# Which heads give VectorE a third mask, and when the low row is copied, in a graph-attention kernel

**Trace summary.** How to read it: one execution, slowest core, us unless ns; L and a number is a source line. 1 busy time by engine, 2 the same in 40 slices (tenths; PEclk the granted TensorE clock), 3 DMA queues, 4 the chain that set the end, 5 groups by cost and what they waited for, 6 DMA issues and landing times.

```text
span 1725.1 us, 13619 instructions
## 1 busy us (share of the span) xinstructions
PE 1382.1 (80%) x3984; PEld 670.1 (39%) x3984; DVE 1430.5 (83%) x2091; ACT 1109.4 (64%) x1749; POOL 663.7 (38%) x487
## 2 busy tenths in 40 slices
PE   6999989987999560777899999769796005998998
PEld 3444445533444230453344444334452002444443
DVE  6655666459999999993999999999959996989874
ACT  3301224359999999944899999998346004777762
POOL 0000002106666647400566666640000006999960
PEclk9999999999999875889999999879889557999999
DMA  7601232010021000000200010403024102112111
GB/s 291 248 0 67 101 125 92 30 38 1 0 67 67 17 1 0 1 0 0 83 17 34 34 51 17 156 1 124 27 101 150 48 16 67 65 49 82 50 36 65
DMA packets 30175, 104.38 MB, mean 61 GB/s; under 512 B 4976, under 2 KB 5872, under 8 KB 29976
## 3 DMA queue, kind: packets, MB, share of 16 engines
q1 hardware_dynamic: 30104, 103.56, 17.0%
HBM read 97.69 MB, written 5.86 MB: 60 GB/s over the span
## 4 chain that ended last, share of the span: by engine, by line
DVE 37%; PE 36%; issue 11%; POOL 8%; ACT 7%; DMA 1%; SPq 0%; ACTq 0%; DVEq 0%; POOLq 0%
PE ps L1403 10%; DVE ps L1114 8%; POOL arena L466 7%; DVE arena L1114 7%; DVE arena L1304 7%; PE ps L1430 5%; PE ps L1477 4%; DVE ps L1226 2%; PE ps L1731 2%; PE ps L1636 2%; PE ps L1499 2%; PE ps L1538 2%; PE ps L1447 2%; DVE arena L1219 1%; DVE arena L1228 1%
## 5 line engine op out<-in xcount | busy, mean ns | idle before, releaser
L1403 PE MATMUL ps<-arena 128*128 128x512 f32 x858 | 379.4, 599 | 9.0 <-ACT arena L650 7.2
L457 POOL TENSOR_SCALAR arena<-arena 128x1 f32<-128x1 f32 x192 | 182.7, 952 | 260.0 <-ACT arena L572 258.5
L572 ACT ACTIVATE arena<-arena 128x1354 bf16<-128x1354 f32 x192 | 273.5, 1424 | 8.4 <-POOL arena L451 2.4
L1114 DVE SCALAR_TENSOR_TENSOR ps<-arena 128x1354 f32<-128x1354 f32 x168 | 273.9, 1630 | 0.6
L1114 DVE SCALAR_TENSOR_TENSOR arena<-arena 128x1354 bf16<-128x1354 f32 x168 | 272.6, 1623 | 0.4
L580 ACT ACTIVATE arena<-arena 128x1354 bf16<-128x1354 f32 x192 | 270.8, 1410 | 0.0
L1403 PEld LDWEIGHTS ps<-arena 128*128 128x128 f32 x858 | 164.0, 192 | 212.5 <-issue 200.6
L458 POOL TENSOR_SCALAR arena<-arena 128x1 f32<-128x1 f32 x192 | 235.8, 1228 | 18.6
L1731 PE MATMUL ps<-arena 128*128 128x512 f32 x528 | 209.4, 555 | 34.9 <-ACT arena L842 20.0
L466 POOL TENSOR_TENSOR arena<-arena 128x1354 f32<-128x1354 f32 x68 | 219.8, 3265 | 13.8 <-DVE arena L1366 13.8
L1499 PE MATMUL ps<-arena 128*128 128x512 f32 (+2 forms) x568 | 189.5, 485 | 16.0 <-ACT arena L658 8.7
(11 more groups left out here) (195 smaller groups left out, 1924.1 us busy)
## 6 DMA issues: line engine op xcount, KB each, us to landing
arena<-adjT_blocks SPq DMA_DIRECT2D x44, 704.0 KB, 4.0
arena<-score_rows SPq DMA_DIRECT2D x24, 677.0 KB, 4.1
arena<-adj_rows SPq DMA_DIRECT2D x22, 704.0 KB, 5.1
arena<-adjT_rows SPq DMA_DIRECT2D x22, 704.0 KB, 5.4
arena<-L_gnn_U SPq DMA_DIRECT2D x4, 1024.0 KB, 9.3
x_spill<-arena SPq DMA_DIRECT2D x1, 2816.0 KB, 9.1
arena<-x_spill SPq DMA_DIRECT2D x1, 2816.0 KB, 11.2
arena<-x SPq DMA_DIRECT2D x1, 2048.0 KB, 11.0
```

The source lines that it names most:

```text
L457: step(e.tensor_scalar(ge[:, c], signs[:, c], float(N), mid[:, c], ALU.add, ALU.mult))
L572: e.activation(ACT_SCRATCH[0], E[:, t, :], ACT.Sign, bias=mid[:, t:t + 1], accum_out=signs[:, t:t + 1]).then_inc(S["act_sum"], 1)
L1114: e.scalar_tensor_tensor(out=OWN_SCRATCH[passes[0] % 2], in0=E[:, t, :], scalar=mid[:, t:t + 1], in1=E[:, t, :], op0=ALU.is_gt, op1=ALU.mu ...
L1403: last = e.matmul(acc, lhs[:, k, :], rhs[:, k, :], start=(k == 0), stop=(k == NT - 1 and not last_open))
```

**Timings so far.**

| what | value |
|---|---|
| time before, median of three runs | 1730.52 us (1728.57 to 1731.0) |
| the profiled execution's own time | 1726.97 us |
| its span in the profile | 1725.1 us |
| VectorE busy | 1430.5 us (83% of the span) |
| TensorE busy | 1382.1 us (80%) |
| ScalarE busy | 1109.4 us (64%) |
| GpSimd busy | 663.7 us (38%) |
| the masks in GpSimd (line 466) | 219.8 us in 68 additions, first at 1439.2 us, last at 1661.8 us |

**Computes.**

```python
Wh = jnp.einsum('nf,hfd->hnd', x, W)
e_src = jnp.einsum('hnd,hd->hn', Wh, a1)
e_dst = jnp.einsum('hnd,hd->hn', Wh, a2)
e = jax.nn.leaky_relu(e_src[:, :, None] + e_dst[:, None, :], ALPHA)
e = jnp.where(adj[None] > 0, e, NEG)
att = jax.nn.softmax(e, axis=-1)
h = jnp.einsum('hnm,hmd->hnd', att, Wh)
h = jax.nn.elu(h)
```

**Patch.** The lists of tiles whose mask VectorE adds change places: even heads (0, 2, 4, 6) have three such tiles, 2, 5 and 9, and odd heads two, 3 and 9. GpSimd adds the mask to the other tiles. The copy of the next head's low row stands in ScalarE's order behind the exponential of tile 7 and no longer behind that of tile 8.

```diff
-    BY_VECTOR = ((3, 9), (2, 5, 9)) * (HEADS // 2)
+    BY_VECTOR = ((2, 5, 9), (3, 9)) * (HEADS // 2)
     BY_POOL = [[k for k in range(NT) if k not in mine] for mine in BY_VECTOR]
...
                     if k == 3 and h >= 3 and b:
                         elu(h // 2 - 1)
-                    if k == 8 and h < HEADS - 1:
+                    if k == 7 and h < HEADS - 1:
                         keep_low(h + 1)
```

**Estimate beforehand.** GpSimd was taken to pace the heads: 1.5 + 2 x 0.58 + 1.07 us gave 3.7 us less up to the last head, with the end unmoved. Forecast 1726.8 us, range 1723.5 to 1730.2.

**After the run.** Run time stayed within half a per cent, down by 0.28%.

The changed kernel takes 1723.11 us (median of 8 runs, 1722.53 to 1726.97), the kernel before 1728.22 us (median of 8 runs, 1727.17 to 1731.0, the three of before among them). The ratio is 0.9972, with an interval of 0.9961 to 0.9983: faster, by 0.28%, beyond the interval.

A forecast was written before the change was run, and what follows sets the result against it.

The forecast's parts named there:

- GpSimd's pace decides: In the heads, GpSimd sets the pace; the gain can only be its idle time and the head in which work lies.
- The forecast for a pair of heads: An even and an odd head together: 57.42 us before, 56.84 us after, 0.58 less.
- the even head, put at 26.92 us: Even head after the change: three masks on VectorE without division, 12.26 + 1.15 + 13.51 = 26.92 us.
- the odd one, put at 29.92: Odd head after the change: 27.22 us and two holds of GpSimd of 1.35 us, 29.92 us.
- The first head's 1.4 us less: First head, which has no copies to wait for: 1.4 us less.
- The wait that was to stay in even heads: GpSimd's 1.15 us in even heads: tile 6 waits for tile 2's slot, whose exponential stands behind the previous head's copies.
- The gain up to the end of the heads: To the last head's start: 1.5 + 2 x 0.58 + 1.07 for the seventh head, 3.7 us in all.
- The way to a slower time that was named: Early low copy holds ScalarE until tile 10 is written, delaying odd heads' exponentials 1.5 us; even heads' wait doubles: 1733 us.
- The second half: Part of the slower case, in even heads: GpSimd's wait doubles.
- The step that failed: Absolute time of the whole changed kernel, predicted at 1726.8 us with the change giving 3.7 us less.
- The lower end: Lower end of the whole kernel's predicted range: 1723.5 us.
- The sum of the change: Whole kernel: 3.7 us less, gained before the last head; TensorE's end of 16.17 us from the fifth exponential does not move.

**Why the change made the kernel faster, and why the predicted range still missed.**

**The main cause, shown.** GpSimd paces the heads, and most of the gain is a wait at the start of each head that it no longer has. With the low copy behind tile 8, ScalarE took the exponential of tile 8, then the copy, and only then could VectorE write the next head's first scores: GpSimd ran out of work for 0.38 to 0.39 us at seven head starts. At the start of head 3 in the kernel before (the exponential of tile 8, the copy, the first score writes):

```profile
1517.23 1.42 ACT L842 ACTIVATE arena<-arena 128x1354 f32<-128x1354 f32 x1 [1.29 <-POOL arena L466]
1518.56 1.29 ACT L873 ACTIVATE ps<-arena 128x1354 f32<-128x1354 f32 x1
1519.93 3.16 DVE L1366 SCALAR_TENSOR_TENSOR arena<-arena,ps 128x1354 f32<-128x1354 f32 x2 [1.31 <-ACT ps L873]
```

GpSimd's first mask of that head began at 1521.63 us, after a wait of 0.38. The same place in the changed kernel, where the copy stands first and GpSimd begins the head at 1522.81 us without a wait:

```profile
1517.44 1.28 ACT L873 ACTIVATE ps<-arena 128x1354 f32<-128x1354 f32 x1
1518.83 2.86 ACT L842 ACTIVATE arena<-arena 128x1354 f32<-128x1354 f32 x2
1520.39 3.16 DVE L1366 SCALAR_TENSOR_TENSOR arena<-arena,ps 128x1354 f32<-128x1354 f32 x2 [0.16 <-ACT arena L842]
```

Behind tile 7 the copy is done while GpSimd still has masks to add. The score write now begins 2.42 us ahead of the head's first mask and no longer 1.70, and what ends VectorE's wait is the exponential that frees the slot. Moving the copy alone shortened the stretch from GpSimd's first mask to TensorE's last unbroken run (the last seven tiles of the last head) from 215.43 to 212.35 us, 3.08 us where the whole change took 3.68 from it, and the total by 0.22% (0.13 to 0.31%).

**The lists, shown in the traces alone.** With the lists alone changed, the stretch was 0.76 us shorter; the total, at 0.9995 of the time before (0.9985 to 1.0005), does not show it. They do two things, of which the second takes back almost half of the first. Through the first seven heads GpSimd adds 59 masks instead of 60, and VectorE one more; a mask is 2.77 us and a hold by VectorE about 1.35, so this is worth some 1.4 us. Little of it is paid back in the last head, which has the extra mask: GpSimd's last mask there ends 0.4 us later relative to TensorE's last run, but that run began at the same distance from the head's start (18.11 us) and took 16.27 instead of 16.17 us. Against that stand GpSimd's waits with the low copy left behind tile 8: up to the last head they grow by 0.6 us, as the 1.15 us of head 1 and the two waits of about 0.5 us in each of the heads 3 and 5 come back as 1.27 us in each of the heads 2, 4 and 6.

**Point by point.** That GpSimd's pace decides held: its idle time in the heads fell and its busy time stayed at 219.7 us. The forecast for a pair of heads, 56.84 us, was measured at 56.83; that it fits to 0.01 us is luck, as the even head, put at 26.92 us, took 27.0 and the odd one, put at 29.92, took 29.8. The first head's 1.4 us less came as 27.17 to 25.78 with the lists changed alone. The wait that was to stay in even heads did, at 1.27 us and not 1.15. The reason given for it, that the exponential which frees the slot stands behind the copies of the head before, holds in head 2 of the changed kernel: those copies run to 1506.1 us, the exponential of tile 2 begins at 1506.16, and the score write for tile 6 follows at 1507.62. The gain up to the end of the heads, put at 3.7 us, was 3.68.

**The way to a slower time that was named** was that the early copy holds ScalarE until VectorE has written tile 10, and so delays the odd heads' exponentials by 1.5 us. The first half happens at the end of the heads 3 and 5, and at none of the others, as the timeline of the changed kernel around the end of head 3 shows (ScalarE and VectorE):

```profile
1545.92 1.61 DVE L1366 SCALAR_TENSOR_TENSOR arena<-arena,ps 128x1354 f32<-128x1354 f32 x1
1547.45 2.59 DVE L1371 TENSOR_TENSOR arena<-arena 128x1354 f32<-128x1354 f32 x1
1547.62 1.30 ACT L873 ACTIVATE ps<-arena 128x1354 f32<-128x1354 f32 x1 [1.59 <-DVE arena L1366]
1548.85 2.72 ACT L842 ACTIVATE arena<-arena 128x1354 f32<-128x1354 f32 x2
1550.39 3.16 DVE L1366 SCALAR_TENSOR_TENSOR arena<-arena,ps 128x1354 f32<-128x1354 f32 x2 [0.35 <-ACT arena L842]
```

ScalarE idles 1.59 us until tile 10 is written (1545.92 + 1.61), then copies. But VectorE writes the next head's first tile from 1550.39 us, and GpSimd, still at tile 10, shows no wait at this head start at all: the delay fits into its slack. The second half, even heads' waits twice as long (2.3 us), did not come: they are 1.27 us.

**The step that failed** is the one that set the absolute time: the predicted 1726.8 us, with a range from 1723.5, is the 1730.52 us of three runs less the 3.7 us of the change. But the rows came from an execution of 1726.97 us, and eight runs, these three among them, put the kernel before at 1728.22 us (the five new ones at 1727.60; 30 and 12 later runs of it at 1727.73 and 1727.04). That is 2.3 of the 3.7 us by which the measured 1723.11 us lies under the forecast; the other 1.4 us is the measured difference of 5.1 us against the 3.7 in the heads, and its cause stays open: profiles of the two kernels, paired by when they reach the heads, place 0.3 to 0.7 us of it ahead of the first mask, where two executions of one kernel differ by up to 4.4 us. The lower end left 3.3 us under the likeliest time for all of this, and missed by 0.4 us. The sum of the change was sized rightly, as far as the traces show it; the start that it was taken from was some 2.3 to 3.5 us too high. From the later medians the same sum would have given 1723.3 to 1724.0 us.

The Trainium skill, on the page "SBUF — State Buffer", section "SBUF: two separate sides", says that a VectorE instruction with two inputs in SBUF contends with a GpSimd instruction that reads SBUF, and that the one that starts first keeps the shared ports for its whole length. The traces agree: additions of GpSimd take 2.77 us, and 4.02 to 4.12 where one of VectorE's masks, the division or the ELU falls into them. In the changed kernel that is 26 of the 68, one for each of VectorE's 26 such operations. Of these, 23 began while the addition before was running and are recorded with 2.0 to 3.9 us; three, ahead of which GpSimd was idle, took 1.56 us. All 26 ended 1.40 to 1.49 us after the start of the addition that they held up. The score writes with one operand in PSUM, 1.62 us each, run beside them without such a hold.

**What to carry to other kernels.**

Where one engine paces a loop, look at its short waits at the seams of the loop: what it waits for there may be a small copy that another engine does one place too late, and moving it one tile ahead cost the pacing engine nothing here, as it still had work queued. Changing which iteration carries work can move waits as well as remove them (one of 1.15 and four of about 0.5 us came back as three of 1.27), so count them in all iterations. And for a change of a few tenths of a per cent, measure a stretch inside one trace (here within 0.05 us from profile to profile) beside the total, and forecast an absolute time from more than three runs, with a range as wide as these differ.

**What the runs showed of the hardware.**

In these six profiles a kernel comes to its heads at one of two times, some 4 us apart. Two profiles of the changed kernel, each in the stretch ahead of the heads from 1240 to 1300 us (length; busy time of the engines; then TensorE's granted clock, DMA share and GB/s), first the one with the first mask at 1442.85 us, then the one with it at 1438.47:

```profile
1240.00:1300.00 60.00, 56.16 (x223) 34.57 (x222) 39.48 (x91) 24.33 (x38) 0.00 (x0) 0.83 0.24 82
```
```profile
1240.00:1300.00 60.00, 55.60 (x229) 34.10 (x228) 41.89 (x94) 28.73 (x43) 0.00 (x0) 0.89 0.28 97
```

TensorE's granted clock was 0.83 of full speed in one and 0.89 in the other, and the later execution got fewer instructions done in these 60 us (223 matmuls against 229). The kernel before shows the same pair of values, 0.89 in the profile with the first mask at 1439.16 us and 0.83 in the one with it at 1443.15. The change has no part in it, and it is as large as what the change gives. But only about half of the 4 us arises in this stretch. The same VectorE instruction near its start (line 1236) begins at 1239.70 and 1237.61 us in the two profiles of the changed kernel, so 2.09 of 4.38 us were there before, gathered in earlier stages; in the kernel before it is 1.59 of 3.99 us. What decides between the two was not tried, and whether the lower clock is the cause of the other half was not either.
